# Token numbers scattered in place of token rows, with a single f32 pass and written-out loops in the layer-1 attention

**Trace summary.** How to read it: one execution, slowest core, us unless ns; L and a number is a source line. 1 busy time by engine, 2 the same in 40 slices (tenths; PEclk the granted TensorE clock), 3 DMA queues, 4 the chain that set the end, 5 groups by cost and what they waited for, 6 DMA issues and landing times. The chain is left out here.

```text
span 1865.3 us, 46100 instructions
## 1 busy us (share of the span) xinstructions
PE 1456.5 (78%) x15966; PEld 1048.9 (56%) x15967; DVE 1248.9 (67%) x2548; ACT 971.7 (52%) x2016; POOL 764.1 (41%) x736
## 2 busy tenths in 40 slices
PE   6997799999999985735177248798888898888876
PEld 3554344444444444634045138798888898755554
DVE  6774799999999984543066557858588954444333
ACT  4664677777777772213176135646466645433332
POOL 5554311111111112217600236657576758366555
PEclk9998799999999996556578568969699957899999
DMA  4778433333333300003154554444445530522211
GB/s 108 189 186 219 114 77 66 76 66 68 74 68 74 66 20 7 1 11 116 43 219 169 143 138 84 81 76 81 75 80 95 85 52 2 150 56 58 56 54 31
DMA packets 114528, 159.97 MB, mean 86 GB/s; under 512 B 29354, under 2 KB 90544, under 8 KB 109136
## 3 DMA queue, kind: packets, MB, share of 16 engines
q1 hardware_dynamic: 107728, 145.44, 33.9%
q0 software_dynamic: 6656, 12.64, 2.3%
HBM read 87.41 MB, written 66.13 MB: 82 GB/s over the span
## 5 line engine op out<-in xcount | busy, mean ns | idle before, releaser
L719 ACT ACTIVATE BIG<-psST 128x512 f32<-128x512 f32 (+1 forms) x768 | 362.2, 523 | 140.1 <-PE psST L680 129.2
L741 DVE TENSOR_REDUCE NM<-psS 128x2 f32<-128x512 f32 (+3 forms) x512 | 392.5, 807 | 43.4 <-PE psS L662 36.4
L1299 POOL TENSOR_TENSOR HX<-HX 128x512 f16<-128x512 f32 x256 | 303.2, 1189 | 214.1 <-ACT HX L1410 213.3
L1405 ACT ACTIVATE HX<-psST 128x512 f32<-128x512 f32 x256 | 153.0, 598 | 253.1 <-PE psST L1338 250.6
L1454 DVE TENSOR_REDUCE NM<-psS 128x4 f32<-128x512 f32 x256 | 174.5, 684 | 122.2 <-PE psS L1321 121.4
L1353 PE MATMUL psO<-HX,VG 128*128 128x128 f16 x2048 | 181.8, 240 | 36.3 <-DVE HX L1463 35.9
L609 POOL TENSOR_TENSOR BIG<-BIG 128x128 f32<-128x128 f32 x64 | 26.2, 409 | 425.0 <-DVE BIG L759 401.1
L674 PE MATMUL psST<-BIG 50*128 50x512 bf16 (+3 forms) x1024 | 143.4, 302 | 45.5 <-ACT BIG L719 26.9
L693 PE MATMUL psO<-BIG 128*32 128x512 f32 (+3 forms) x2048 | 178.1, 443 | 0.0
L1353 PEld LDWEIGHTS psO<-HX,VG 128*128 128x128 bf16 x2048 | 145.3, 109 | 43.3 <-DVE HX L1463 41.9
L1366 PE MATMUL psF<-LOG,HX 128*128 128x18 f32 x1024 | 163.0, 286 | 1.0 <-DVE BIG L1509 1.0
(11 more groups left out here) (182 smaller groups left out, 2976.5 us busy)
## 6 DMA issues: line engine op xcount, KB each, us to landing
BIG<-k_parts SPq DMA_DIRECT2D x256, 64.0 KB
BIG<-q_stack SPq DMA_DIRECT2D x64, 192.0 KB
r_parts<-r SPq DMA_DIRECT2D x24, 512.0 KB, 3.6
BIG<-q_parts SPq DMA_DIRECT2D x192, 64.0 KB
BIG<-r_parts SPq DMA_DIRECT2D x32, 384.0 KB
q_stack<-OT_all SPq DMA_DIRECT2D x32, 192.0 KB, 2.8
k_parts<-OT_all SPq DMA_DIRECT2D x32, 192.0 KB, 2.9
BIG<-k_parts SPq DMA_DIRECT2D x64, 96.0 KB
```

Of the source, the lines that this page charges most:

```text
L719: nc.scalar.activation(PR[:, v % PRING, ab, 0:w], psST[:, (2 * v + ab) % 3, 0:w], ACT.Exp)\
L741: ins = nc.vector.tensor_reduce(heads[:, :, 4 * hp + qb:4 * hp + qb + 1], psS[:, 2 * u % 4:2 * u % 4 + 2, c0:c0 + (qb + 1) * P], AX.X, ALU ...
L1299: nc.gpsimd.tensor_tensor(P21[:, v % RING, :], PR1[:, v % RING, :], P11[:, v % RING, :], ALU.subtract).then_inc(p21_done, 1)
L1405: nc.scalar.activation(PR1[:, v % RING, :], psST1[:, v % 2, :], ACT.Exp).then_inc(exp1_done, 1)
```

**Timings so far.**

- median of 3 runs: 1866.77 us (1861.59 to 1885.8)
- profiled execution, its time: 1867.2 us
- profiled execution, its span: 1865.3 us
- TensorE clock granted, mean: 0.857 of full
- busy: PE, PEld: 1456.5 (78%), 1048.9 (56%)
- busy: DVE, ACT, POOL: 1248.9 (67%), 971.7 (52%), 764.1 (41%)
- DMA: 159.97 MB

**Computes.**

```python
xn = _layernorm(x)
x = x + _L0_attn_ref(xn, ...) + _L0_ffn_ref(xn, ...)
xn = _layernorm(x)
x = x + _L1_attn_ref(xn, ...) + _L1_ffn_ref(xn, ...)

def _L1_attn_ref(query, ...):          # T = 16, B = 512, 16 heads of 8
    q, k, v = ...                      # projections, to (B * H, T, d)
    scores = einsum('nqd,nkd->nqk', q, k) + einsum('nqd,qkd->nqk', q, rel_k)
    probs = softmax(scores)
    attn = einsum('nqk,nkd->nqd', probs, v) + einsum('nqk,qkd->nqd', probs, rel_v)
    return attn @ out_w.T + out_b

def _L1_ffn_ref(hidden_states, ...):   # E = 8 experts, inner width 352
    routing_indices = argmax(einsum('sbh,eh->sbe', hidden_states, router_w))
    for e in range(8):                 # each token through its one expert
        ye = (silu(xe @ gate_w[e].T) * (xe @ up_w[e].T)) @ down_w[e].T
        out = out + where(routing_indices == e, ye, 0)
    return out
```

**Patch.**

- The normed rows go from the layer-norm block to `token_rows[:, 0]` by plain DMA; x2 goes to `token_rows[:, 1]`. Only token numbers (one f32 each) are scattered, to `order`, two indirect DMAs per group of the layer-1 attention. An expert block gathers both halves of 128 rows with one indirect DMA, eight blocks ahead.
- The routing arithmetic is split in three and put behind parts of the projections.
- In the layer-1 attention the product with V is one f32 product, in four column tiles of 32; the psF product is made in two row tiles of 64; the maxima are split in two parts, V and the probabilities not at all. There are five operand slots in place of four, and the stacks are loaded by 7 DMAs in place of 13.
- The loops of the projections, the layer-1 attention and the experts are written out.

```diff
@@ layer norm block
+                for b in range(B):
+                    sp.wait_ge(xs_ready, b + 1)
+                    ...
+                    sp.dma_start(token_rows[b * S:(b + 1) * S, 0].rearrange("(n p) d -> p n d", p=P), XS[:, b % 4])\
+                      .then_inc(xs_stored[b % 2], 16)
...
-                    nc.gpsimd.tensor_copy(HX[:, b, :, 0:D], XS[:, b % 2]).then_inc(xs_copied, 1)
@@ projections and routing
-                with dve.Fori(0, NST) as st:
+                for st in range(NST):
...
+                    if st == 0:
+                        choose()
+                    if st == 2:
+                        count_blocks()
+                place()
...
-                pool.wait_ge(pos_ready, 2)
-                for b in range(B):
-                    for st in range(NST):
-                        j = b * NST + st
-                        pool.indirect_dma_start(sorted_x, bass.IndirectOffsetOnAxis(pos[:, j:j + 1], 0),
-                                                HX[:, b, st, :], None).then_inc(scattered, 16)
-                pool.wait_ge(scattered, 16 * NTILE)
@@ layer-1 attention
+        NSLOT = 5
...
-        L_T, L_S, L_V, L_E, L_F, L_N = 2, 16, 20, 22, 31, 37
+        L_T, L_S, L_V, L_E, L_F, L_N = 2, 16, 18, 19, 28, 34
...
+                    for t, r0, r1 in Q_RUNS:
+                        sp.dma_start(stacked(QS1, r0, r1), q[t:t + 1].to_broadcast([r1 - r0, HD, 2 * NBT * P]))\
+                          .then_inc(stack1_in[g], 16)
+                    for r0, r1 in K_RUNS:
+                        sp.dma_start(stacked(KS1, r0, r1), k[0:r1 - r0]).then_inc(stack1_in[g], 16)
...
-                for t in range(B):
-                    for h in range(2):
-                        sp.dma_start(RV1[64 * h + 32:64 * h + 32 + B, t, h * (HD + 1):h * (HD + 1) + HD],
-                                     a["relv"][MAXREL - t:MAXREL - t + B, :]).then_inc(rv_in, 16)
+                for n in range(4):
+                    c0 = n % 2 * (HD + 1)
+                    sp.dma_start(RV1[GW * n:GW * n + HD + 1, :, c0:c0 + HD + 1], ...).then_inc(rv_in, 16)
+                    for t in range(B):
+                        sp.dma_start(RV1[GW * n + B:GW * n + 2 * B, t, c0:c0 + HD],
+                                     a["relv"][MAXREL - t:MAXREL - t + B, :]).then_inc(rv_in, 16)
...
-                with pool.Fori(0, NG1) as j:
-                    for v in range(GU1):
-                        pool.wait_ge(p11_done, j * GU1 + (v + 1))
-                        nc.gpsimd.tensor_tensor(P21[:, v % RING, :], PR1[:, v % RING, :], P11[:, v % RING, :],
-                                                ALU.subtract).then_inc(p21_done, 1)
+                for j in range(NG1):
+                    pool.wait_ge(pv1_done, j * 2 + 2)
+                    nc.gpsimd.tensor_copy(VG1[:, j % 2, :, :, 0:HD], VT[:, j].rearrange("p (k h e) -> p k h e", k=NBT, e=HD))\
+                      .then_inc(vg1_done, 1)
+                    if j >= 1:
+                        for n in range(2 * j - 2, 2 * j + (2 if j == NG1 - 1 else 0)):
+                            pool.indirect_dma_start(order, bass.IndirectOffsetOnAxis(pos[:, n:n + 1], 0),
+                                                    tokens[:, n:n + 1], None).then_inc(scattered, 16)
...
-                        for n, k in enumerate(ks):
-                            for m, part in enumerate((P11, P21)):
-                                ins = nc.tensor.matmul(psO1[:, v // 2 % 2, n * P:(n + 1) * P], VG1[:, g, k, 64 * h:64 * h + P],
-                                                       part[:, v % RING, n * P:(n + 1) * P], start=(h == n == m == 0),
-                                                       stop=(h == m == 1 and n == 3))
+                        for n in range(4):
+                            for c, w in enumerate(range(v - 3, v + 1)):
+                                h, ks = blocks1(w)
+                                ins = nc.tensor.matmul(psO1[GW * c:GW * (c + 1), v // 4 % 2, n * P:(n + 1) * P],
+                                                       VG1[:, v // GU1 % 2, ks[n], h, :],
+                                                       PR1[:, w % PRING1, n * P:(n + 1) * P], start=True, stop=True)
...
-                            ins = nc.tensor.matmul(psF1[:, t, :], OS1[:, v // GU1 % 2, t].rearrange("p k s -> p (k s)"),
-                                                   RV1[:, t, :], start=True, stop=True)
+                            for f in range(2):
+                                r64 = rows(f, 64)
+                                ins = nc.tensor.matmul(psF1[r64, t, :], OS1[r64, v // GU1 % 2, t].rearrange("p k s -> p (k s)"),
+                                                       RV1[r64, t, :], start=True, stop=True)
...
-                        nc.scalar.copy(P11[:, v % RING, :], PR1[:, v % RING, :]).then_inc(p11_done, 1)
+                        nc.scalar.copy(OS1[:, v // GU1 % 2, :, 4 * m:4 * m + 4, :],
+                                       psO1[:, v // 4 % 2, :].rearrange("p (k t s) -> p t k s", k=4, t=B)).then_inc(o1_evac, 1)
@@ experts
-                    sp.dma_start(XB[:, s, :], sorted_x[bass.ds(n * P, P), :]).then_inc(xb_in[s], 16)
...
+                pool.wait_ge(x2_out, 16 * B)
...
+                    pool.indirect_dma_start(XR[:, n % XRING].rearrange("p a d -> p (a d)"), None,
+                                            token_rows.rearrange("s a d -> s (a d)"), bass.IndirectOffsetOnAxis(TOK[:, n:n + 1], 0),
+                                            bounds_check=B * S - 1, oob_is_err=False).then_inc(xr_in[n % 4], 16)
...
+                for n in range(XRING):
+                    gather(n)
+                for n in range(NBLK):
+                    scatter(n)
+                    if n + XRING < NBLK:
+                        gather(n + XRING)
```

More of the change, by code:

```diff
@@ L708, in _ @@
                     act.wait_ge(hs_pre, n + 1)
-                    nc.scalar.activation(HX[:, n, :, 0:D], HX[:, n, :, 0:D], ACT.Tanh).then_inc(hs_ready, 1)
+                    nc.scalar.activation(HX[:, n], HX[:, n], ACT.Tanh).then_inc(hs_ready, 1)
                 def body(i, u, has):
@@ L964, in _ @@
                 act.wait_ge(p_act, 1)
-                with act.Fori(0, NST) as st:
+                for st in range(NST):
                     def second(k):
@@ L1031, in _ @@
[L1031 to L1047, removed]
@@ new lines, in count_blocks @@
+                def count_blocks():
+                    dve.wait_ge(e_rank, 1)
+                    link(nc.vector.tensor_copy(TOT, psTot.rearrange("p j e -> p e j")))
+                    for e in range(NE):
+                        ins = nc.vector.tensor_tensor_scan(INC[:, e, :], ones64, TOT[:, e, :], 0.0, ALU.mult, ALU.add)
+                    link(ins)
+                    for e in range(NE):
+                        ins = nc.vector.tensor_scalar(ET.rearrange("p j e -> p (j e)")[:, e * NTILE:(e + 1) * NTILE], iota64,
+                                                      INC[:, e, NTILE - 1:NTILE], None, ALU.is_lt)
+                    link(ins)
+                    link(nc.vector.tensor_reduce(nblk, ET.rearrange("p j e -> p (j e)").rearrange("p (e n) -> p e n", e=NE),
+                                                 AX.X, ALU.add))
+                    link(nc.vector.tensor_tensor_scan(incb, ones64[:, 0:NE], nblk, 0.0, ALU.mult, ALU.add))
+                    link(nc.vector.tensor_tensor(baseb, incb, nblk, ALU.subtract))
+                    link(nc.vector.tensor_scalar(baseb, baseb, float(P), None, ALU.mult))
@@ L1101, in _ @@
                     third(NSP - 1)
+                    if st == 0:
[3 more added lines that the diff above has]
+                place()
             @block.tensor
             def _(pe):
-                pe.wait_ge(e_const, 80)
-                pe.wait_ge(e_oh, 1)
                 oh = OH.rearrange("p j e -> p (j e)")
-                nc.tensor.matmul(psRT[:, 0, :], before, oh, start=True, stop=True)
-                nc.tensor.matmul(psRT[:, 1, :], onesm, oh, start=True, stop=True).then_inc(e_rank, 1)
                 pe.wait_ge(p_in, 80)
-                with pe.Fori(0, NST) as st:
+                for st in range(NST):
+                    if st == 2:
+                        pe.wait_ge(e_const, 80)
+                        pe.wait_ge(e_oh, 1)
+                        nc.tensor.matmul(psRT[:, 0, :], before, oh, start=True, stop=True)
+                        nc.tensor.matmul(psRT[:, 1, :], onesm, oh, start=True, stop=True).then_inc(e_rank, 1)
                     for j in range(NIT):
@@ L1204, in program @@
             "ost1_ready", "o1T_ps", "o1T_sb", "y1_ps", "x2_done"))
-        GU1, NU1, STEPS1 = 8, 32, NG1 // 4
-        L_T, L_S, L_V, L_E, L_F, L_N = 2, 16, 20, 22, 31, 37
+        GU1 = 8
+        L_T, L_S, L_V, L_E, L_F, L_N = 2, 16, 18, 19, 28, 34
         MROW = 104
         def skewed1(eng, body):
-            for u in range(NU1):
```

(130 more changed lines are left out.)

317 lines of the change are left out of this document (130 added, 187 removed).

**Effect.** The edit saved 1.9% of the run time.

| | before | after |
|---|---|---|
| median of 10 runs each | 1872.59 us (1853.85 to 1890.12) | 1826.17 us (1823.18 to 1836.82) |
| ratio, 95% interval | | 0.9807 (0.977 to 0.9844) |
| profiled execution: span | 1865.3 us | 1823.7 us |
| TensorE clock granted, mean | 0.857 | 0.852 |

What follows compares the result with a forecast made beforehand. It took PE to bound the layer-1 attention, with DVE almost as full. From 1867 us it took 45 (scatters), 10 (routing), 45 (attention), 10 (experts), and added 5 (first gather) and 5 (attention start): about 1767 us, range 1695 to 1835.

Steps and rivals of the forecast that it cites:

- the scatters: Projection stage: stalls of ACT and DVE, with PE, are the price of 64 token-row scatters; moving them out saves about 45 us.
- the routing: Projection stage: the DVE routing chain, some 20 us, goes into gaps of the projections; 10 us counted.
- the start of the attention: Layer-1 attention start: loses about 5 us, since 68 small loads stand ahead of the first maxima where 32 stood.
- PE as the bound of the layer-1 attention: Layer-1 attention: PE bound; a group falls from about 12.3 to 11 us, with shorter waits, 45 us over 32 groups.
- The experts: Expert stage: written-out loops and one gather per block give 10 us, less 5 for the first gather awaiting x2 stores.
- The strongest way to slower: Layer-1 attention: column and row tiles do not overlap, some 200 us more, ending near 1960 us; chance of slower 0.05.
- The row of layer 0: Layer-0 stage, cited for overlapping column tiles: a 443 ns record costs 87 ns of busy time for 512 columns.

**Why the prediction was right in direction and wrong in size.**

**The main cause.** The change made the kernel 1.9% faster (1872.59 to 1826.17 us) since it took 64 scatters of 516-byte rows out of the projection block, and it made it only 1.9% faster since it merged the 13 loads of an attention group into 7. With the scatters alone left out of the old kernel its projection block fell from 229.6 to 167.2 us. With the 13 loads alone put back into the new kernel the ratio to the old one fell from 0.9807 to 0.9425, that is 1764 us. That this is almost the forecast (1767) is in part luck: the scatters and the routing gave some 19 us more than forecast, and the start of the attention lost 18 us more, even with the 13 loads.

**The scatters: right, and too small.** It was said that the stall of 45 us in which ScalarE, VectorE and PE stood with no producer at work was the price of the scatters, and that the routing would save another 10 us by its new places. That PE stood too was right, with 22.4 and 20.4 us put down to no producer. The scatters were worth 62 us, the routing and the written-out loops 12. The 45 us left out one wait of the kernel before (total, times, longest), in front of the same cast of ScalarE:

```profile
ACT r L1003 <- issue: 12.3, 1, 12.3
```

With it ScalarE's unexplained waits are 57.8 us, close to the 62 measured.

**PE as the bound of the layer-1 attention: the step that failed.** It was said that PE's work per group would fall from about 12.3 to 11 us, and that the waits would shrink, 45 us in all. The 12.3 us were read from 20 us at full clock; over 360 us of the stage before (PE's busy time and records lead the row; granted clock, DMA share and GB/s end it) a group of 161 records took 14.7 us:

```profile
1140.00:1500.00 360.00, 312.65 (x3956) 299.71 (x3955) 286.82 (x540) 216.26 (x394) 234.36 (x197) 0.89 0.48 83
```

The work fell further, to 10.0 us at full clock: four column tiles and two row tiles overlap, and the product with V and the psF product together went from 345 to about 190 us of busy time. But from its first transposed scores on the stage gained 0.8 us. The forecast took PE's 18 of 20 busy us as the limit and read nothing of the loads, though a DMA share of 0.57 stood in the same row; in the kernel before they moved at 66 to 98 GB/s with about eight of 16 DMA engines and hardly paused (the mean share of 0.48 in the row above). The diff said that 13 loads become 7; the forecast had no term for it. The Trainium skill's page "DMA: Bandwidth & Descriptors", section "Why a DMA increments its semaphore by 16 and not by 1", says that a copy issued by SyncE or ScalarE runs on the largest number of engines up to 16 that divides the outermost size, sizes of 1 left out, of both of its sides. By that rule a load with an outermost size of 3 gets three engines, one of 2 gets two, and one of eight rows gets eight. The traces agree: a busy share of about 0.15 of 16 engines with the merged loads, 0.46 to 0.53 with the 13.

**What the slow loads did.** A group took 15.3 us in the middle of the stage, where PE needs 10.0 at full clock. Six of the seven loads of a group bring 768 KB; at the 57 GB/s measured while they run that is about 14 us, an estimate of the term that the forecast lacked. PE waited 113.6 us behind the start of the stage for the row maxima, whose small DMAs stand right behind a load in SyncE's queue. That it is mainly the loads' rate, and less the queue's order, was shown from both sides. With the maxima on another queue, or ahead of the load, the wait for them fell to about 2 us and one of 60 to 64 us turned up at the scores, for the loads; the ratio was 0.9613 and 0.9709, and a group still took 14.7 to 14.8 us. With a third of each load left out (the keys) a group took 11.6 us, and the ratio was 0.9182.

**The start of the attention: a term that was mis-sized.** 5 us were counted for 68 small loads ahead of the first maxima where 32 had stood. It was 34 us: PE stood 41.3 us for the first maxima, whose DMAs were issued behind all 68 and behind the experts' weights. The 13 loads put back gave 11 of them. With the small loads on ScalarE's queue the start was 17 us shorter in the trace, but the whole kernel was no faster beyond its interval (0.9803).

**The experts: right.** 5 us were forecast, 10 less 5; the block went from 257.0 to 252.8 us. PE's wait for the first gather was 9.9 us, where it had waited 3.8 for its first rows; the gain of 10 from the loops and the gathers was not measured apart.

**The strongest way to slower** was that tiles would not overlap, near 1960 us. They overlapped: a record of 322 ns cost 43 ns of busy time. The row of layer 0 that was read against it, 87 ns for 512 columns, is a mean over four widths from 128 to 512; its records of 128 columns cost 50 ns (25.7 us for 512), close to the 43 measured.

**Open.** Through what the scatters held the other engines up was not seen; the trace names no producer. Nor was it tried whether loads that spread over all 16 engines would bring the group down to PE's 10 us; with the 13 loads put back it still took 13.8 us, with a DMA share of 0.52 over the whole stretch. The one load of 48 rows, which moves 229 GB/s for 2 us, says that it is worth a try.

**What to carry to other kernels.**

Before work is taken from the busiest engine of a stage, read what each other stream of the stage costs by itself, the DMA queue too: here it ran at nearly PE's pace and became the limit once PE got faster and the loads slower. Fewer and larger DMAs are no gain by themselves; look at the busy share of the DMA engines while they run, and at the outermost sizes of both sides. When a wait for a small DMA appears, see what is ahead of it in its queue, and test the rate of that before its order.

**What the runs showed of the hardware.**

- 64 indirect scatters on GpSimd, one per 1.27 us, made ScalarE, VectorE and PE stand up to 21.3, 21.1 and 20.4 us at a time, though none of these engines waited for the scattered rows; without them the same loop had no such gap. Beside two scatters of 4-byte rows per attention group the longest wait of that kind was 3.7 us (ScalarE).
- A load of the same bytes kept 0.12 to 0.20 of the DMA engines busy at 49 to 74 GB/s (2-us windows, 1276 to 1286 us) in one form, and 0.46 to 0.53 at 66 to 98 GB/s in the other: about eight engines moved less than twice what two or three did. Right behind the issue of a load of 48 rows it was 0.95 and 229 GB/s.
- Waits that went away did not all come back as time: with the maxima on another queue the granted clock over 340 us was 0.77 in place of 0.81, and PE was busy 62.3 ns a record (278.13 us for 4462) in place of 54.8 (234.20 for 4275). With a third of each load gone it was 0.90, and 53.1 ns. The share of PE's busy time in 1-us windows at 0.50 (1110 to 1420 us) was 47%, 25% and 20%. At 0.50 a run of 32 records of the product with V took 1.94 us, at 1.00 it took 1.08.
